# Three layer norms applied by ScalarE instead of VectorE, and the block of zero rows issued later on the sync queue

## The chip, the core and the metric

The kernel runs on one core of one Trainium2 chip. The metric is the time of one execution on the device in microseconds (us); three executions of the kernel before took 5779.48, 5787.94 and 5789.49 us, so the median is 5787.94 us. The engines are TensorE (PE, its weight loads PEld), VectorE (DVE), ScalarE (ACT), GpSimd (POOL) and SyncE (SP), which here only issues transfers.

## The reference

The input x holds 32 batches of 100 rows by 256 columns; each batch has a context of 1444 rows. Four sublayers follow one another, each with its residual:

```
x = x + cross_attention_0(layernorm(x), ctx)          # 16 heads of 16
x = x + lookup_ffn(layernorm(x))                      # 688 inner, silu gate
x = x + cross_attention_1(layernorm(x), ctx, mask)    # queries and output projection quantised to 8 bit
x = x + mixture_of_experts(layernorm(x))              # 12 experts, 3 per row
layernorm(x) = (x - mean(x)) / sqrt(var(x) + eps)     # per row, no weights
```

Both attentions read the same context with different weights. The mixture routes all 3200 rows, so it starts when the first three sublayers of all batches are done.

## The kernel before, in words

**Two parts.** The first part (the passes) does the two attentions and the lookup FFN for the 32 batches; the second part (from about 4.8 ms on) does the mixture. The change bears on the first part.

**Slots.** The first part is a chain of slots. `slot_a(b)` has as its main job the scores, exponentials and values of attention 0 for batch b, and as its side job the keys, values and row maxima of attention 1 for batch b-1. `slot_b(b)` has attention 1 of batch b-1 as main job and the keys, values and maxima of attention 0 for batch b+1 as side job. Each slot has 48 steps g (`G`), and every engine runs the same list of steps in its own order of instructions. At a step PE does one group of scores (line 671) and one group of values (lines 690 and 692), and, by the tables `CHUNKS`, `MAIN_AT` and `SIDE_AT`, pieces of the keys and values (lines 711 and 716) and units of row maxima (line 738). ACT exponentiates the scores (line 998), POOL forms the low half of the probabilities (line 1203), DVE reduces the maxima (line 1354). PE has two banks for the maxima, so unit u waits for DVE's reduction of unit u-2.

**The chain of small steps.** Beside this, each slot carries steps of a chain at the step numbers in the tables `PE_A`, `PE_B`, `ACT_A`, `ACT_B`, `DVE_A`, `DVE_B`, `POOL_AT`. Slot A prepares the query of batch b+1 (norm `y0`, projection) and finishes attention 1 of batch b-2. Slot B finishes attention 0 of batch b, then norm `y1`, the lookup FFN, norm `y2`, and the quantised query of attention 1. The three norms are built alike: DVE takes statistics (line 1408), mean and variance (line 1413), variance plus eps (line 1416); POOL raises it to the power -0.5 (line 1207, `rstd`); DVE applies both (line 1420, `norm_apply`) at steps 3, 14 and 32. `y0` is turned by PE at step 6 of slot A, `y1` at step 15 of slot B, and `y2` is quantised by DVE from step 33 on (line 1425 and following).

**SP's list.** SP issues the transfers of a slot in a fixed order, each held by a semaphore. Slot A: the query of attention 1 (`load_qhat(1, b-1)`, lines 482 and 484), the context of the next batch, the keys (`load_khat(1, b-1)`, 18 transfers of line 498), then `zero_rows(b-1)` (line 513), the residual input x (line 533), the store of x3 (line 536), the maxima rows of the main job (`load_max(0, b, 1)`, line 506) and those of the side job (`load_max(1, b-1, 0)`). Slot B: `load_qhat(0, b+1)`, x of a later batch (line 548), the context parts to memory (line 464, 1536 KB), x2 (line 554), `load_khat(0, b+1)`, `load_max(1, b-1, 1)`, the context parts back (line 472), x2 out (line 562), `load_max(0, b+1, 0)`.

**Who waits for these.** PE waits for the keys and the query of the side job before its first unit of their maxima, at step 17 (lines 726 and 727), and for the maxima rows before the scores of steps 0 and 24:

```
665            if g % (G // 2) == 0:
666                te.wait_ge(m_rows[g // (G // 2)][l], 16 * 2 * (b + 1))
726                te.wait_ge(qhat_ready[l], 16 * 8 * (b + 1))
727                te.wait_ge(khat_ready[l], 16 * 18 * (b + 1))
```

**Zero rows.** The mixture scatters its rows into `xd_dram`, whose unused slots must hold zeros. `zero_rows` writes 345 rows of 1 KB per batch from a tile with three partitions (lines 509 to 513). The scatter waits for all 32 of them on POOL, after the passes.

Of the kernel before, what the change touches and what calls it, by code (L numbers as in the profile page):

```python
# [73 lines left out]
ACT_A = {'q0T': 7, 'q0N': 10, 'o1T': 13}  # L74
ACT_B = {'oT': 9, 'y1T': 15, 'ffn0': 21, 'ffn1': 23, 'ffn2': 26, 'q1T': 37, 'q1N': 44}
# [101 lines left out]
def program(nc, a, out, ctx, sem, sems):  # L177
# [57 lines left out]
    rstd = sb(p1, "rstd", [S, 1], F32)  # L235
# [128 lines left out]
    ln_rstd = {k: sem(f"ln_rstd_{k}") for k in ("q0", "ffn", "q1")}  # L364
    steps = ("oT", "wo", "y1T", "ffn0", "ffn1", "ffn2", "down", "q1T", "q1", "q1N",
# [4 lines left out]
    dv = {k: sem(f"dv_{k}") for k in ("y1", "h0", "h1", "h2", "x1", "x2", "q1i", "q1n", "q1lo", "o1i", "x3", "y0", "q0n", "q0lo")}  # L370
# [5 lines left out]
    e_in = sem("e_in")  # L376
# [45 lines left out]
    def _(sp):  # L422
# [92 lines left out]
        def slot_a(b):  # L515
            side, post, prep = b - 1, b - 2, b + 1
            if exists(side):
                load_qhat(1, side)
            if exists(prep):
                load_ctx(prep)  # L520
            if exists(side):
                sp.wait_ge(flag_ready, 1)
                flag = sp.value_load(mask_flag[0:1, 0:1], min_val=0, max_val=1)
                hold(sc_done[1], side * G)
                with sp.If(flag > 0):
                    sp.dma_start(mask_sb[:, 0:T], a["mask"][side]).then_inc(mask_ready, 16)
# [82 lines left out]
        for k in range(3):  # L609
            sp.dma_start(b2p[k * E:(k + 1) * E, :], b2_k[:, k, :]).then_inc(e["b2_in"], 16)  # L610
# [27 lines left out]
    def _(te):  # L638
# [253 lines left out]
        te.wait_ge(e_in, 16 * N_SMALL)  # L892
# [9 lines left out]
        te.wait_ge(cst, N_CST)  # L902
# [10 lines left out]
        te.wait_ge(e["b2_in"], 48)  # L913
# [19 lines left out]
        def hidden(t):  # L933
            te.wait_ge(e["yT"], NT + t + 1)
            n = of_tile[t]
            for i in range(HT):
                q = GROUPS * t + i // 2
                if i % 2 == 0 and q >= 4:
                    te.wait_ge(h_done, 2 * E + chunks_of(q - 4))
# [28 lines left out]
        te.wait_ge(cst, N_CST + 3)  # L968
# [16 lines left out]
    def _(ac):  # L985
# [148 lines left out]
        for n in range(NT):  # L1134
            if n % 5 == 0:
                ac.wait_ge(e["routed"], n // 5 + 1)
                nc.scalar.activation(y_rows[:, n:n + 5, 0:D], X[:, n:n + 5, :], ACT.Copy).then_inc(y_hi, 1)
# [43 lines left out]
    def _(po):  # L1181
# [63 lines left out]
        po.memset(tri[:, :], 1.0).then_inc(cst, 1)  # L1245
        po.memset(oh[:, :, :], 0.0).then_inc(cst, 1)
        po.iota(iota_i[:, :], pattern=[[1, CT]], base=0, channel_multiplier=0).then_inc(cst, 1)
        po.wait_ge(cst, 3)

        po.affine_select(out=tri[:, :], in_=tri[:, :], compare_op=ALU.is_gt, fill=0.0, base=0,  # L1250
                         pattern=[[1, 128]], channel_multiplier=-1).then_inc(cst, 1)
        for k in range(3):
            po.wait_ge(cst, 4 + k)
            po.affine_select(out=oh[:, :, :], in_=oh[:, :, :], compare_op=ALU.not_equal, fill=1.0, base=-E * k,
                             pattern=[[-1, E], [0, 128]], channel_multiplier=1).then_inc(cst, 1)
        for c in range(5):
            po.wait_ge(y_hi, c + 1)
            po.tensor_tensor(y_rows[:, 5 * c:5 * c + 5, D:2 * D], X[:, 5 * c:5 * c + 5, :], y_rows[:, 5 * c:5 * c + 5, 0:D],
                             ALU.subtract).then_inc(lo_done, 1)
        for i in range(W_POOL):  # L1260
            n, m = i // 2, i % 2
            po.wait_ge(h_done, i + 1)
# [8 lines left out]
        for t in range(CT):  # L1271
            po.wait_ge(h_done, 2 * E + (t + 1) * HT)
# [4 lines left out]
        for n in range(NT):  # L1277
# [4 lines left out]
            if n == 3:  # L1282
                po.memset(ind, 1.0).then_inc(cst, 1)
                po.wait_ge(cst, N_CST + 1)
                po.affine_select(out=ind, in_=ind, compare_op=ALU.is_ge, fill=0.0, base=0,
                                 pattern=[[128, NT], [-S, B]], channel_multiplier=1).then_inc(cst, 1)
                po.wait_ge(cst, N_CST + 2)
                po.affine_select(out=ind, in_=ind, compare_op=ALU.is_ge, fill=0.0, base=S - 1,
                                 pattern=[[-128, NT], [S, B]], channel_multiplier=-1).then_inc(cst, 1)
# [3 lines left out]
    def _(ve):  # L1293
# [148 lines left out]
        def chain_a(b, g):  # L1442
            post, prep = b - 2, b + 1
            if exists(prep):
# [7 lines left out]
                if g == DVE_A["apply"]:  # L1452
                    norm_apply(x_q, "q0", prep).then_inc(dv["y0"], 1)
# [28 lines left out]
        def chain_b(b, g):  # L1482
# [19 lines left out]
            if g == DVE_B["apply"]:  # L1502
                norm_apply(x1, "ffn", b).then_inc(dv["y1"], 1)
# [38 lines left out]
        L_POST0, L_POST1 = 27 - 9, 10  # L1542
# [89 lines left out]
        ve.wait_ge(e_in, 16 * N_SMALL)  # L1632
# [7 lines left out]
        ve.wait_ge(cst, 3)  # L1640
# [100 lines left out]
        ve.wait_ge(cst, N_CST + 3)  # L1741
# [17 lines left out]
N_CST = 7  # L1759

# [38 lines left out]
```

## Time and profile before

| | before |
|---|---|
| median of 3 runs | 5787.94 us |
| profiled execution, its own time | 5800.47 us |
| its span in the profile | 5798.7 us |
| PE busy | 4561.5 us, 79% |
| DVE busy | 3722.6 us, 64% |
| POOL busy | 3127.6 us, 54% |
| ACT busy | 2474.3 us, 43% |
| mean share of the 16 transfer engines on SP's queue | 32.0% |
| mean granted clock of PE | 0.869 |

No engine is busy all the time. The busy share is a mean over stages with different limits, so what a step costs is read where the next engine waits for it: in the list of waits, in the timeline of one slot pair, and in tables of stretches that give each engine's busy time, PE's granted clock and the share of the transfer engines. A slot pair lasts about 141 us; the one between 2358 and 2499 us (slot A to 2425.9) stands for the others.

### The profile page before, as it was taken

The numbers are of one execution on the slowest core, as the hardware profiler recorded it, in microseconds if no ns is written. First come the engines' busy times: TensorE is split into PE (matmuls) and PEld (weight loads), VectorE is DVE, ScalarE is ACT, GpSimd is POOL, SyncE is SP. The second block draws the span as 40 slices with busy tenths as digits, with TensorE's granted clock in tenths as the row PEclk, the third lists the DMA queues.
The fourth block names the chain that finished last, engine by engine and source line by source line (L and its number), as shares of the span: only waits on it lengthen the run. The fifth ranks groups of instructions, "written<-read, shape, count | busy, mean of one in ns | idle before, by whom it ended". The sixth has DMA issues, their size and how long they took to land.

```text
span 5798.7 us, 125240 instructions
## 1 busy us (share of the span) xinstructions
PE 4561.5 (79%) x48185; PEld 3300.5 (57%) x48185; DVE 3722.6 (64%) x6751; ACT 2474.3 (43%) x5133; POOL 3127.6 (54%) x3450
## 2 busy tenths in 40 slices
PE   2368888888888888888888888888888874199993
PEld 1236666666666666666666666666666643066662
DVE  6957777777777777777777777777777756211113
ACT  0334555444544445445544554455544433122220
POOL 1516666666666666666666666666666646611115
PEclk7579999999999899989998998999989885599995
DMA  3253333334433333333333333343443322411113
GB/s 78 93 116 75 75 75 75 76 76 85 81 81 78 77 76 75 79 75 79 75 79 75 75 75 76 81 84 78 81 79 76 65 35 81 150 38 38 40 38 94
DMA packets 394204, 440.23 MB, mean 76 GB/s; under 512 B 103164, under 2 KB 369748, under 8 KB 389524
## 3 DMA queue, kind: packets, MB, share of 16 engines
q1 hardware_dynamic: 382900, 394.03, 32.0%
q10 hardware_dynamic: 3520, 18.48, 1.1%
q0 software_dynamic: 7200, 19.67, 1.0%
q8 instruction: 398, 6.52, 0.5%
q14 instruction: 186, 1.52, 0.1%
HBM read 177.39 MB, written 92.57 MB: 47 GB/s over the span
## 4 chain that ended last, share of the span: by engine, by line
PE 47%; DVE 26%; POOL 10%; DMA 6%; issue 5%; SPq 4%; ACT 2%; DVEq 0%; POOLq 0%; ACTq 0%
DVE mx L1354 9%; PE bank L738 7%; POOL rest L1203 7%; PE bank L716 6%; PE bank L941 6%; PE bank L671 6%; PE bank L711 5%; DMA qhat<-m_parts 4%; PE bank L690 4%; PE bank L955 3%; PE bank L806 3%; DVE y L1420 3%; PE bank L755 2%; PE bank L692 2%; DVE k_parts L1382 2%
## 5 line engine op out<-in xcount | busy, mean ns | idle before, releaser
L1203 POOL TENSOR_TENSOR rest<-probs 128x400 bf16<-128x400 f32 x3072 | 2741.5, 910 | 1824.2 <-ACT probs L998 1819.6
L1354 DVE TENSOR_REDUCE mx<-bank 100x1 f32<-100x482 f32 (+1 forms) x3072 | 1907.8, 651 | 795.1 <-PE bank L738 786.0
L998 ACT ACTIVATE probs<-bank 128x400 f32<-128x400 f32 x3072 | 1517.8, 504 | 1930.0 <-PE bank L671 1888.7
L738 PE MATMUL bank<-khat,qhat 128*100 128x482 bf16 (+1 forms) x3072 | 1211.9, 420 | 488.1 <-DVE mx L1354 401.0
L671 PE MATMUL bank<-qhat,khat 128*128 128x200 bf16 x6144 | 1128.4, 269 | 208.8 <-DMA qhat<-m_parts 199.7
L690 PE MATMUL bank<-v_mem,probs 128*128 128x33 bf16 (+1 forms) x12288 | 1209.4, 184 | 73.4 <-POOL rest L1203 65.5
L692 PE MATMUL bank<-v_mem,rest 128*128 128x33 bf16 (+1 forms) x12288 | 1178.6, 179 | 0.0
L690 PEld LDWEIGHTS bank<-v_mem,probs 128*128 128x128 bf16 (+1 forms) x12288 | 971.5, 100 | 260.0 <-POOL rest L1203 136.6
L692 PEld LDWEIGHTS bank<-v_mem,rest 128*128 128x128 bf16 (+1 forms) x12288 | 877.0, 100 | 65.3 <-issue 0.5
L671 PEld LDWEIGHTS bank<-qhat,khat 128*128 128x128 bf16 x6144 | 585.4, 107 | 498.6 <-issue 274.8
L738 PEld LDWEIGHTS bank<-khat,qhat 128*100 128x100 bf16 x3072 | 361.4, 128 | 666.0 <-DVE mx L1354 562.3
L716 PE MATMUL bank<-wv,c_parts 128*128 128x256 bf16 x4608 | 693.1, 292 | 1.7 <-DVE v_mem L1386 1.5
L711 PE MATMUL bank<-c_parts,wk 128*128 128x512 bf16 x2304 | 633.3, 386 | 23.0 <-DVE c_parts L1392 12.2
L716 PEld LDWEIGHTS bank<-wv,c_parts 128*128 128x128 bf16 x4608 | 482.9, 107 | 107.6 <-issue 9.9
L1274 POOL TENSOR_TENSOR arena<-arena 128x640 bf16<-128x640 f32 x86 | 107.7, 1253 | 518.5 <-ACT arena L1168 518.5
L1168 ACT ACTIVATE arena<-bank,b1a 128x128 f32<-128x128 f32 x430 | 139.7, 365 | 563.4 <-PE bank L941 562.9
L1382 DVE SCALAR_TENSOR_TENSOR k_parts<-bank,bk,k_parts 128x512 bf16<-128x512 f32 x384 | 285.0, 742 | 136.1 <-ACT k_parts L1014 136.1
L1720 DVE COPY arena<-bank 128x256 f32<-128x256 f32 x86 | 36.5, 425 | 518.8 <-PE bank L955 518.8
L941 PE MATMUL bank<-arena,w1a 128*128 128x128 bf16 x2580 | 359.2, 234 | 2.2
L711 PEld LDWEIGHTS bank<-c_parts,wk 128*128 128x128 bf16 x2304 | 218.6, 101 | 159.2 <-DVE k_parts L1382 14.8
L1021 ACT ACTIVATE v_mem<-bank 128x512 bf16<-128x512 f32 x384 | 239.4, 623 | 160.5 <-PE bank L716 144.5
L941 PEld LDWEIGHTS bank<-arena,w1a 128*128 x2580 | 245.1, 97 | 107.2 <-issue 6.9
(242 smaller groups left out, 4202.2 us busy)
## 6 DMA issues: line engine op xcount, KB each, us to landing
khat<-k_parts SPq DMA_DIRECT2D x1152, 128.0 KB, 6.1
c_dram<-c_parts SPq DMA_DIRECT2D x32, 1536.0 KB, 6.4
c_parts<-c_dram SPq DMA_DIRECT2D x96, 512.0 KB, 4.1
ctx_t<-in_ctxT SPq DMA_DIRECT2D x32, 1444.0 KB, 6.3
v_mem<-in_mask ACTq DMA_DIRECT2D x32, 564.1 KB
arena<-in_w SPq DMA_DIRECT2D x24, 640.0 KB, 5.8
xd_dram<-zeros SPq DMA_DIRECT2D x32, 345.0 KB
arena<-xd_dram SPq DMA_DIRECT2D x86, 128.0 KB, 2.1
```

Of the source, the lines that this page charges most:

```text
L671: last = te.matmul(o, khat[l][:, j, (t + n) * 128:(t + n + 1) * 128], qhat[l][:, j, :, :].rearrange("p s q -> p (s q)"), start=not masked, ...
L690: te.matmul(o, pb[0:r, 2 * c + 1:2 * c + 256:2], v, start=(t + n == 0 and s == 0), stop=False, skip_group_check=True)
L692: last = te.matmul(o, rest[0:r, g % 4, c:c + 128], v, start=False, stop=(t + n == KT - 1), skip_group_check=True)
L711: last = te.matmul(kv_bank[i % 2][:, :], wk[l][:, pw, k, s * 128:s * 128 + 128], c_parts[:, pc, k, c * 512:c * 512 + 512], start=(n == 0), ...
L716: last = te.matmul(kv_bank[i % 2][:, half * D:(half + 1) * D], c_parts[:, pc, k, t * 128:t * 128 + 128], wv[l][:, pw, k, :], start=(n == 0 ...
L738: te.matmul(o, qhat[l][:, j, s, :], khat[l][:, j, c * MC:c * MC + n], start=not masked, stop=True).then_inc(m_mm[l], 1)
L941: last = te.matmul(hid_at(t, i), w1a[:, n, pw, k * HID + i * 128:k * HID + i * 128 + 128], yTt[t % 2][:, (2 * py + k) * 128:(2 * py + k + ...
L998: nc.scalar.activation(probs[:, g % 4, 0:4 * S], sc_bank[g % 2][:, 0:4 * S], ACT.Exp).then_inc(exp_done[l], 1)
L1021: nc.scalar.activation(vhat[l][:, t:t + 2, :, 0:HD], kv_bank[i % 2][:, :].rearrange("p (n h d) -> p n h d", n=2, h=H), ACT.Copy).then_inc( ...
L1203: po.tensor_tensor(rest[:, g % 4, 0:4 * S], probs[:, g % 4, 0:4 * S], hi, ALU.subtract).then_inc(res_done[l], 1)
L1354: ve.tensor_reduce(mx3[:, h, s * 4 + jj, c:c + 1], mx_bank[u % 2][0:S, 0:min(MC, T - c * MC)], AX.X, ALU.max).then_inc(m_red[l], 1)
L1382: ve.scalar_tensor_tensor(k_parts[:, s, 1, c * 512:c * 512 + 512], kv_bank[i % 2][:, :], bk[l][:, s:s + 1], k_parts[:, s, 0, c * 512:c * 5 ...
```

## The change

Each of the three norms gets its own column of `rstd` and of a new tile `shift`. DVE no longer applies the norm; at the same steps (3, 14, 32) it computes shift = -mean * rstd, one value per row. ACT gets a step (`normed`) at 4 in slot A and at 14 and 32 in slot B, which waits for `shift` and writes y = rstd * x + shift, 100 x 256, as an Identity activation with a scale and a bias per row. DVE waits for `y2` before the first piece of the quantisation. `zero_rows` moves in SP's list from behind the keys of slot A to the end of slot A's list, behind `load_max(1, b-1, 0)`. The remaining lines put four semaphores of the second part (`e_in`, `b2_in`, `cst`, `y_hi`) onto ones that exist already, with the counts raised to match (`N_PRO` = 5); four new semaphores stand in the passes (one per norm for `shift`, and one for `y2`).

```
-ACT_A = {'q0T': 7, 'q0N': 10, 'o1T': 13}
-ACT_B = {'oT': 9, 'y1T': 15, 'ffn0': 21, 'ffn1': 23, 'ffn2': 26, 'q1T': 37, 'q1N': 44}
+ACT_A = {'y0': 4, 'q0T': 7, 'q0N': 10, 'o1T': 13}
+ACT_B = {'oT': 9, 'y1': 14, 'y1T': 15, 'ffn0': 21, 'ffn1': 23, 'ffn2': 26, 'y2': 32, 'q1T': 37, 'q1N': 44}
-    rstd = sb(p1, "rstd", [S, 1], F32)
+    rstd = sb(p1, "rstd", [S, 3], F32)
+    shift = sb(p1, "shift", [S, 3], F32)
...
@@ SP, slot_a
                 load_khat(1, side)
-                zero_rows(side)
...
                 load_max(1, side, 0)
+                zero_rows(side)
...
@@ ACT
+        def normed(key, src, b, done):
+
+            ac.wait_ge(ln_shift[key], b + 1)
+            nc.scalar.activation(y[:, :], src[:, :], ACT.Identity, scale=rstd[:, ln_col[key]],
+                                 bias=shift[:, ln_col[key]]).then_inc(done, 1)
+
         def chain_a(b, g):
             post, prep = b - 2, b + 1
+            if exists(prep) and g == ACT_A["y0"]:
+                normed("q0", x_q, prep, dv["y0"])
...
+            if g == ACT_B["y1"]:
+                normed("ffn", x1, b, dv["y1"])
+            if g == ACT_B["y2"]:
+                normed("q1", x2, b, dv["y2"])
...
@@ POOL
-            po.tensor_tensor(rstd[:, :], veps[:, :], half_neg[0:S, 0:1], ALU.pow).then_inc(ln_rstd[key], 1)
+            po.tensor_tensor(rstd[:, ln_col[key]], veps[:, :], half_neg[0:S, 0:1], ALU.pow).then_inc(ln_rstd[key], 1)
...
@@ DVE
-        def norm_apply(src, key, b):
+        def norm_shift(key, b):
             ve.wait_ge(ln_rstd[key], b + 1)
-            return ve.tensor_scalar(y[:, :], src[:, :], mv[:, 0:1], rstd[:, 0:1], ALU.subtract, ALU.mult)
+            ve.scalar_tensor_tensor(shift[:, ln_col[key]], mv[:, 0:1], -1.0, rstd[:, ln_col[key]],
+                                    ALU.mult, ALU.mult).then_inc(ln_shift[key], 1)
...
-                    norm_apply(x_q, "q0", prep).then_inc(dv["y0"], 1)
+                    norm_shift("q0", prep)
...
-                norm_apply(x1, "ffn", b).then_inc(dv["y1"], 1)
+                norm_shift("ffn", b)
...
-                ln(lambda: norm_apply(x2, "q1", b))
+                norm_shift("q1", b)
             for i in range(3):
                 if g == DVE_B[f"k{i}"]:
+                    if i == 0:
+                        ve.wait_ge(dv["y2"], b + 1)
                     quantise(ln, y, dv["q1i"], i)
```

## Rows read from the trace of the kernel before

**Rows 1.** Chain that ended last, by line, from the page.

```profile
DVE mx L1354 9%; PE bank L738 7%; POOL rest L1203 7%; PE bank L716 6%; PE bank L941 6%; PE bank L671 6%; PE bank L711 5%; DMA qhat<-m_parts 4%; PE bank L690 4%; PE bank L955 3%; PE bank L806 3%; DVE y L1420 3%; PE bank L755 2%; PE bank L692 2%; DVE k_parts L1382 2%
```

**Rows 2.** Stretches of one slot pair: length, busy per engine, clock, transfer share, GB/s.

```profile
2358.00:2391.50 33.50, 31.39 (x357) 22.13 (x355) 29.36 (x59) 19.16 (x38) 21.01 (x26) 1.00 0.68 134
2391.50:2399.40 7.90, 0.06 (x2) 0.05 (x2) 1.21 (x3) 0.00 (x0) 1.59 (x2) 0.63 0.12 26
2399.40:2425.90 26.50, 24.06 (x295) 17.32 (x295) 19.79 (x35) 16.24 (x33) 21.86 (x24) 0.85 0.01 2
2425.90:2456.00 30.10, 25.35 (x262) 17.14 (x262) 22.63 (x38) 14.14 (x28) 15.45 (x19) 0.94 0.72 144
2456.00:2499.00 43.00, 39.05 (x455) 32.06 (x454) 30.38 (x59) 20.68 (x45) 26.76 (x32) 0.84 0.14 41
```

**Rows 3.** Waits over the whole span: us in total, times, longest.

```profile
PE bank L671 <- DMA qhat<-m_parts: 199.7, 64, 8.4
PE bank L738 <- issue: 71.6, 32, 13.6
```

**Rows 4.** Timeline of SP, slot A: start, us, instruction, count.

```profile
2365.14 16.03 SPq L498 DMA_DIRECT2D khat<-k_parts  x18
2381.21 0.84 SPq L513 DMA_DIRECT2D xd_dram<-zeros  x1
2382.10 4.13 SPq L533 DMA_DIRECT2D x_res<-in_x  x1
2386.68 2.98 SPq L536 DMA_DIRECT2D x_dram<-x  x1
2389.77 2.94 SPq L506 DMA_DIRECT2D qhat<-m_parts  x1
```

**Rows 5.** Stretch of 2 us inside PE's wait, columns as in rows 2.

```profile
2396.00:2398.00 2.00, 0.00 (x0) 0.00 (x0) 0.00 (x0) 0.00 (x0) 0.00 (x0) 0.50 0.12 27
```

**Rows 6.** Timeline of PE, scores of step 24 in slot A.

```profile
2399.38 0.49 PE L671 MATMUL bank<-qhat,khat 128*128 128x200 bf16 x2 [7.84 <-DMA qhat<-m_parts]
```

**Rows 7.** Timeline of SP, end of slot A and slot B.

```profile
2423.65 1.44 SPq L506 DMA_DIRECT2D qhat<-m_parts  x2
...
2431.14 0.37 SPq L464 DMA_DIRECT2D c_dram<-c_parts  x1
...
2432.03 13.83 SPq L498 DMA_DIRECT2D khat<-k_parts  x18
```

**Rows 8.** Stretch of 2 us in slot B, columns as in rows 2.

```profile
2450.00:2452.00 2.00, 0.06 (x1) 0.06 (x2) 2.00 (x3) 0.00 (x0) 1.17 (x2) 0.88 0.57 94
```

**Rows 9.** Timeline of PE, first maxima of the side job in slot B.

```profile
2456.11 0.59 PE L738 MATMUL bank<-khat,qhat 128*100 128x482 bf16 x2
```

**Rows 10.** Groups of line 1420: count, busy, mean ns of one, idle before.

```profile
L1420 DVE TENSOR_SCALAR y<-x,mv,rstd 100x256 f32<-100x256 f32 x64 | 142.0, 2218 | 2.3 <-POOL rstd L1207 2.3
L1420 DVE TENSOR_SCALAR y<-x_q,mv,rstd 100x256 f32<-100x256 f32 x32 | 29.0, 907 | 7.5 <-POOL rstd L1207 7.5
```

**Rows 11.** Timelines of POOL, DVE and PE around norm y1.

```profile
2447.89 3.29 POOL L1203 TENSOR_TENSOR rest<-probs 128x400 bf16<-128x400 f32 x4
...
2448.34 2.98 DVE L1420 TENSOR_SCALAR y<-x,mv,rstd 100x256 f32<-100x256 f32 x1
...
2451.94 0.64 PE L738 MATMUL bank<-khat,qhat 128*100 128x480 bf16 x1 [2.34 <-DVE mx L1354]
```

**Rows 12.** Timelines of DVE and ACT around norm y2.

```profile
2480.15 1.55 DVE L1420 TENSOR_SCALAR y<-x,mv,rstd 100x256 f32<-100x256 f32 x1
...
2480.01 0.51 ACT L998 ACTIVATE probs<-bank 128x400 f32<-128x400 f32 x1 [1.14 <-PE bank L671]
```

**Rows 13.** Duration of one, ns min/median/max, of lines 1509, 1511 and 1140.

```profile
L1509 DVE SCALAR_TENSOR_TENSOR hg<-ex,gu x96: 354/357/497, 348.3 to 4708.9; 128x200 f32<-128x200 f32 x96
L1511 DVE TENSOR_TENSOR hbuf<-hg,gu x96: 366/899/986, 348.7 to 4709.3; 128x200 f32<-128x200 f32 x96
L1140 ACT ACTIVATE ytmp<-bank x25: 375/384/387, 4851.7 to 4879.5; 128x256 f32<-128x256 f32 x25
```

More of the change, by code:

```diff
@@ L364, in program @@
     ln_rstd = {k: sem(f"ln_rstd_{k}") for k in ("q0", "ffn", "q1")}
+    ln_shift = {k: sem(f"ln_shift_{k}") for k in ("q0", "ffn", "q1")}
+    ln_col = {k: slice(i, i + 1) for i, k in enumerate(("q0", "ffn", "q1"))}
     steps = ("oT", "wo", "y1T", "ffn0", "ffn1", "ffn2", "down", "q1T", "q1", "q1N",
@@ L368, in program @@
     cp = {k: sem(f"cp_{k}") for k in steps}
-    dv = {k: sem(f"dv_{k}") for k in ("y1", "h0", "h1", "h2", "x1", "x2", "q1i", "q1n", "q1lo", "o1i", "x3", "y0", "q0n", "q0lo")}
+    dv = {k: sem(f"dv_{k}") for k in ("y1", "h0", "h1", "h2", "x1", "x2", "q1i", "q1n", "q1lo", "o1i", "x3", "y0", "y2", "q0n", "q0lo")}
     lk = {k: sem(f"link_{k}") for k in ("post0", "post1", "qprep0")}
     x_q_in, x_res_in, x2_in_s, x2_out, x3_out = (sem(n) for n in ("x_q_in", "x_res_in", "x2_in_s", "x2_out", "x3_out"))
-    e_in = sem("e_in")
     x_io = [sem(f"x_io{i}") for i in range(5)]
@@ L379, in program @@
     got_in = [sem(f"got_in{i}") for i in range(4)]
-    y_hi = sem("y_hi")
     disp = sem("disp")
-    cst = sem("cst")
     tick = sem("tick")
-    e = {k: sem(f"e_{k}") for k in ("var", "routed", "yT_mm", "yT", "logits", "exp", "b2_in", "acc", "small")}
+    e = {k: sem(f"e_{k}") for k in ("var", "routed", "yT_mm", "yT", "logits", "exp", "acc", "small")}
     h_mm, h_done, lo_done = sem("h_mm"), sem("h_done"), sem("lo_done")
@@ L890, in logits @@
             last.then_inc(e["logits"], 1)
-        te.wait_ge(e_in, 16 * N_SMALL)
+        te.wait_ge(attn_weights, 16 * (N_DMA + N_SMALL))
         for n in range(NT):
@@ L901, in _ @@
         logits(NT - 1)
-        te.wait_ge(cst, N_CST)
+        te.wait_ge(pool_pro, N_PRO + N_CST)
         te.wait_ge(e["routed"], AT_SUMS)
@@ L912, in _ @@
         te.wait_ge(e["routed"], AT_PLACES)
-        te.wait_ge(e["b2_in"], 48)
+        te.wait_ge(attn_weights, 16 * (N_DMA + N_SMALL + 3))
         te.sem_inc(tick, 1)
@@ L938, in hidden @@
                 if i % 2 == 0 and q >= 4:
-                    te.wait_ge(h_done, 2 * E + chunks_of(q - 4))
+                    te.wait_ge(h_done, 5 + 2 * E + chunks_of(q - 4))
                 for j, (k, pw, py) in enumerate(TERMS):
@@ L966, in _ @@
         back(CT - 1)
-        te.wait_ge(cst, N_CST + 3)
+        te.wait_ge(pool_pro, N_PRO + N_CST + 3)
         for n in range(NT):
@@ L1136, in _ @@
                 ac.wait_ge(e["routed"], n // 5 + 1)
-                nc.scalar.activation(y_rows[:, n:n + 5, 0:D], X[:, n:n + 5, :], ACT.Copy).then_inc(y_hi, 1)
+                nc.scalar.activation(y_rows[:, n:n + 5, 0:D], X[:, n:n + 5, :], ACT.Copy).then_inc(h_done, 1)
             ac.wait_ge(e["yT_mm"], n + 1)
@@ L1244, in _ @@
             po.tensor_tensor(rst[:, 5 * c:5 * c + 5], veps2[:, 5 * c:5 * c + 5], half_neg[:, 0:5], ALU.pow).then_inc(lo_done, 1)
[L1245 to L1248, printed above, removed]
+        po.memset(tri[:, :], 1.0).then_inc(pool_pro, 1)
+        po.memset(oh[:, :, :], 0.0).then_inc(pool_pro, 1)
+        po.iota(iota_i[:, :], pattern=[[1, CT]], base=0, channel_multiplier=0).then_inc(pool_pro, 1)
+        po.wait_ge(pool_pro, N_PRO + 3)
         po.affine_select(out=tri[:, :], in_=tri[:, :], compare_op=ALU.is_gt, fill=0.0, base=0,
-                         pattern=[[1, 128]], channel_multiplier=-1).then_inc(cst, 1)
+                         pattern=[[1, 128]], channel_multiplier=-1).then_inc(pool_pro, 1)
         for k in range(3):
-            po.wait_ge(cst, 4 + k)
+            po.wait_ge(pool_pro, N_PRO + 4 + k)
             po.affine_select(out=oh[:, :, :], in_=oh[:, :, :], compare_op=ALU.not_equal, fill=1.0, base=-E * k,
-                             pattern=[[-1, E], [0, 128]], channel_multiplier=1).then_inc(cst, 1)
+                             pattern=[[-1, E], [0, 128]], channel_multiplier=1).then_inc(pool_pro, 1)
         for c in range(5):
-            po.wait_ge(y_hi, c + 1)
+            po.wait_ge(h_done, c + 1)
             po.tensor_tensor(y_rows[:, 5 * c:5 * c + 5, D:2 * D], X[:, 5 * c:5 * c + 5, :], y_rows[:, 5 * c:5 * c + 5, 0:D],
@@ L1271, in _ @@
         for t in range(CT):
-            po.wait_ge(h_done, 2 * E + (t + 1) * HT)
+            po.wait_ge(h_done, 5 + 2 * E + (t + 1) * HT)
             full = hid[t % 2].rearrange("p i c -> p (i c)")
@@ L1282, in _ @@
             if n == 3:
-                po.memset(ind, 1.0).then_inc(cst, 1)
-                po.wait_ge(cst, N_CST + 1)
+                po.memset(ind, 1.0).then_inc(pool_pro, 1)
+                po.wait_ge(pool_pro, N_PRO + N_CST + 1)
                 po.affine_select(out=ind, in_=ind, compare_op=ALU.is_ge, fill=0.0, base=0,
-                                 pattern=[[128, NT], [-S, B]], channel_multiplier=1).then_inc(cst, 1)
-                po.wait_ge(cst, N_CST + 2)
+                                 pattern=[[128, NT], [-S, B]], channel_multiplier=1).then_inc(pool_pro, 1)
+                po.wait_ge(pool_pro, N_PRO + N_CST + 2)
                 po.affine_select(out=ind, in_=ind, compare_op=ALU.is_ge, fill=0.0, base=S - 1,
-                                 pattern=[[-128, NT], [S, B]], channel_multiplier=-1).then_inc(cst, 1)
+                                 pattern=[[-128, NT], [S, B]], channel_multiplier=-1).then_inc(pool_pro, 1)
     @block.vector
@@ L1540, in chain_b @@
                 ve.tensor_scalar(mask_flag[:, :], kv_bank[0][0:1, 0:1], 0.0, None, ALU.is_gt).then_inc(flag_ready, 1)
[L1542 removed]
+        L_POST0, L_POST1 = 17, 10
         def slot(main, side, chain, b):
@@ L1631, in _ @@
             link(ve.memset(order[:, i:i + 1], float(E - i)))
-        ve.wait_ge(e_in, 16 * N_SMALL)
+        ve.wait_ge(attn_weights, 16 * (N_DMA + N_SMALL))
         link(ve.memset(b2p[:, :], 0.0))
@@ L1759 @@
 N_CST = 7
+N_PRO = 5
 def kernel(**inputs):
```

12 lines of the change are left out of this document (6 added, 6 removed).

## The prediction

> **What bounds the kernel now.** I read the page first: the chain that ended last changes hands all the time. By line no entry has more than 9%, and two entries touch the change: the transfer of the maxima rows (qhat<-m_parts) with 4% and the norms (y, line 1420) with 3% [rows 1]. So nothing is bound by one engine's throughput; the time lies in hand-overs. The next view was the table of stretches of one slot pair [rows 2]. It shows where PE has nothing: 7.9 us in slot A with PE at 0.06 us busy, and in the first 30.1 us of slot B 25.35 us busy; in the other stretches PE is busy 91 to 94%. The list of waits names the first hole: PE waits 199.7 us in all for the maxima rows, longest 8.4 [rows 3]; per slot A with a zero block (31 of them have scores of attention 0) that is 6.4 us.
>
> The timelines tell why. SP issues the 18 key transfers of slot A, then the zero block in 0.84 us, and from there every issue is slow: 4.13 us, 2.98 us, 2.94 us for transfers that SP issues elsewhere in 0.3 to 0.7 [rows 4, 7]. While PE waits, the transfer share is 0.12 of 16 engines, which is two engines busy, at 27 GB/s [rows 5]. So the zero block runs on few engines and the maxima rows queue behind it: PE starts again at 2399.38 [rows 6], 18 us after the block was issued at 2381.21. I take from this that the block holds its engines for about 17 us (issue to about 2398), and that what is issued later on the same engines lands after it.
>
> **The norms, step by step.** DVE's 64 norms y1 and y2 take 142.0 us and the 32 y0 take 29.0 us [rows 10], together 171. The slot shown has 2.98 for y1 and 1.55 for y2 [rows 11, 12]; y1 starts while POOL runs four operations in a row (2447.89 to 2451.18) and ends 0.1 us after them. Two SBUF operands and one column of output as scalar_tensor_tensor is not in the trace. Bounds: the nearest row is line 1509, the same instruction on two SBUF tiles, 357 ns with 200 columns and hardly ever more; line 1511 right behind it, a tensor_tensor, spreads from 366 to 899 [rows 13]. I take 0.2 us, with 0.9 as the upper end. DVE is thus relieved of 171 - 96 x 0.2 = 152 us (85 at the upper end). ACT gets 96 x 0.38 = 37 us (line 1140, 256 columns, 384 ns [rows 13]; it reads PSUM, so I keep 0.3 to 0.6); ACT has 14.14 us busy of 30.1 and 20.68 of 43.0 in slot B [rows 2] and hides it.
>
> What reaches the end? y0 lies ahead of step 17 of slot A, where PE waits for the keys anyway: 71.6 us in 32 waits of PE at line 738 with no releaser but "issue" [rows 3], and the keys come from SP's 16.03 us list [rows 4]. Worth 0. y1: DVE stands 2.98 us, so no maxima are reduced and PE waits 2.34 us [rows 11]; this goes. But it lies ahead of slot B's step 17, so its worth depends on the keys there (next part). y2 heads a latency chain: before, y2 is there 1.55 us after its start; after, 0.2 + 0.38 + about 0.1 of hand-over, so 0.9 us earlier (0.2 to 1.1), x 32 = -29. The new wait of ACT for shift: behind it stand the exponentials of steps 5, 15 and 33. At y2 ACT had waited 1.14 us for PE before 2480.01 and shift would come at 2480.35, y2's activation then ends by 2480.8 and the next exponential moves from 2480.01 by some 0.8 us at most [rows 12]; PE's scores need it two steps later. I take 0 and keep +0.3 x 32 = +10.
>
> The Trainium skill, SBUF — State Buffer, "Who interferes with whom", states that a DVE instruction with two SBUF inputs contends with a GpSimd instruction that reads SBUF. Line 1511 agrees (median 899 against a minimum of 366) and line 1509 does not (357) [rows 13]. By the rule the shift would take up to 0.9 us like line 1511 and y2 would gain 0.2 instead of 0.9, the sum 22 us more; I go by line 1509.
>
> **The zero block, step by step.** Taken out of the middle of slot A: the 31 waits go, -200 us [rows 3]. PE's clock is 0.50 in the wait [rows 5] and 0.85 on average in the 26.5 us after it, where PE is busy 24.06 [rows 2]; at the full level this work would be shorter by up to 24.06 x 0.15 = 3.6 us, but POOL is busy 21.86 in the same stretch, so I take 1.5 per slot (0 to 3), -46. What is late next there: nothing before 2391.5, when PE arrives; the maxima rows would land some 2.7 us after DVE's copy, about 2390.6.
>
> Put in at the end of slot A: SP issues it behind the two m_parts transfers, at 2425.2 [rows 7]. It then holds its engines for 17 us, to about 2442. Behind it in SP's order stand eight query transfers, x, the 1536 KB of context parts (before at 2431.14), x2 and the 18 key transfers (before from 2432.03, 13.83 us [rows 7]). In the last of them the share falls to 0.57 between 2450 and 2452 [rows 8], so the keys are in at about 2452, 20 us after the context parts began. PE asks for them at 2456.11 [rows 9], without y1's wait at about 2453. Two bounds for the keys after: if only the few engines are behind, they begin their 20 us at 2442 and end at 2462; if SP's own issues are held too (four issues took about 12 us behind the block in slot A, rows 4 and the next m_parts), the context parts go out at about 2444.5 and the keys land at 2465. I take 2464. PE's first side maxima move from 2456.1 to 2464, +7.9 us, and y1's gain disappears in that wait, being ahead of it. PE now stands for 11 us, so the clock falls there as it did in slot A: +1.5 us. There are 30 slots B with keys to load and a block before them: 30 x 9.4 = +282. The two slots B without get y1's gain, 2 x 2.9 = -6. At the end of the passes POOL's scatter waits for all 32 blocks, the last of which is out more than 50 us ahead either way: 0.
>
> The Trainium skill, DMA: Bandwidth & Descriptors, "Why a DMA increments its semaphore by 16 and not by 1", says that the count of engines is the largest k up to 16 that divides the slowest dimensions, and that the lowest-numbered k are used. By this three partitions give three engines, the m_parts transfers use the same three, and key transfers use all 16 and so wait too. The share of 0.12 shows two still busy at that time [rows 5].
>
> **Sum.** -200 - 46 + 282 - 29 - 6 = +1 us on the profiled execution's own 5800.47 us. That execution is 12.5 us above the median of the runs shown, so the forecast for a median is about 5789 us: no change, the stall moves from slot A to slot B and the norms pay for the rest.
>
> **Rivals.**
> (1) The block hides at its new place. For it: the transfer engines are nearly idle just before (share 0.01 in the stretch up to 2425.9 [rows 2]), so 6 of the 17 us are free, and the keys have 4 us to spare. Against it: 6 + 4 is less than 17. If the other engines' work isn't held behind it, -200 - 46 - 29 remain and y1 gives 31 x 2.9 = -90: -365, 5425 us. Half-way (keys at 2457) gives about 5560.
> (2) Slower: SP is held behind the block. Its place is the eight query transfers; each may wait some 3 us as the three did [rows 4], until the block is through at 2442; then five of them, x, the context parts and x2 still have to go out, so the keys start at 2446.5 instead of 2432.03 and land at 2467. Price: 3 us more than in the sum for each of 30 slots, +90: 5880. It makes the kernel slower from keys later than about 2464.4.
> (3) ACT's order costs: the exponentials behind the three new waits delay POOL and PE by 1 us in each: 96 x 1 less y2's gain: about +60, 5850.
> (4) The clock: PE's level in the second half of slot B (0.84 over 43 us with 39.05 busy [rows 2]) rises because the chain behind y2 is shorter; 3 us per slot, 5700.
>
> **Chances.** The moved stall as forecast 0.56, with its own range of 5730 to 5850; rival (1) 0.14, (2) 0.19, (3) 0.05, (4) 0.06. A change under 0.2% (11.6 us) can't be told from none in this kernel. The forecast splits into faster 0.22, same 0.13, slower 0.21; with (1) and (4) on the faster side, and (2) and (3) on the slower but for 0.02, it gives faster 0.42, same 0.15, slower 0.43. Range 5690 to 5875: it leaves out most of (1) and the upper edge of (2).
>
> **What would show it.** Right: no PE wait on qhat<-m_parts at step 24 of slot A and a stretch there of 26 to 27 us instead of 34.4; a wait of PE at line 738 in slot B of 8 to 12 us, before the first maxima on the new keys, 30 times, with a transfer share near 0.12 to 0.19 ahead of it; SP issues of lines 482 and 484 of 2 to 4 us behind the zero block; line 1420's place taken by 96 short operations under 0.4 us; ACT's Identity of 0.38 us. Wrong: slot B no longer than 73 us (then rival 1), or keys issued later than 2446.5 on this slot's clock (rival 2).

## The result, and the profile after

The changed kernel takes 5881.08 us (median of 4 runs, 5874.25 to 5885.56) against 5785.13 for the kernel before on the same chip: 1.0165 times, 95% interval 1.0148 to 1.0183. It is slower by 96 us. The forecast was 5789 with a range up to 5875, so the time lies 6 us outside the range and on the side of rival (2). The profiled execution took 5885.56 us with a span of 5883.8, which is 85 us more than that of before.

Two views of the changed kernel say where the time went. First its list of waits (us in total, times, longest), which answers [rows 3]:

```profile
PE bank L738 <- issue: 392.0, 63, 13.7
...
ACT y L1061 <- DVE shift L1432: 209.0, 65, 7.0
...
PE bank L671 <- DMA qhat<-m_parts: 20.5, 33, 2.6
```

The wait for the maxima rows fell from 199.7 to 20.5 us, and the wait of the side maxima of line 738 rose from 71.6 to 392.0, in 63 places instead of 32. PE won 179 us in slot A and lost 320 in slot B.

Then the stretches of one slot pair, cut as in [rows 2] (length, busy per engine PE, PEld, DVE, ACT, POOL, clock, transfer share, GB/s):

```profile
2396.50:2421.50 25.00, 23.30 (x251) 15.99 (x255) 21.76 (x44) 14.46 (x29) 15.33 (x19) 1.00 0.88 157
2421.50:2431.80 10.30, 8.46 (x99) 6.48 (x97) 6.61 (x15) 4.80 (x10) 4.95 (x7) 0.83 0.24 42
2431.80:2457.10 25.30, 22.90 (x303) 17.00 (x300) 21.51 (x39) 16.41 (x34) 24.87 (x26) 0.93 0.01 2
2457.10:2483.00 25.90, 21.77 (x231) 14.35 (x234) 20.15 (x34) 12.74 (x26) 14.06 (x19) 1.00 0.43 111
2483.00:2499.00 16.00, 5.56 (x49) 4.26 (x47) 3.75 (x10) 2.87 (x6) 2.56 (x3) 0.72 0.77 114
2499.00:2505.00 6.00, 6.00 (x76) 5.08 (x75) 3.04 (x6) 2.70 (x7) 3.01 (x4) 0.90 0.33 91
2505.00:2541.00 36.00, 32.14 (x361) 25.74 (x359) 24.63 (x52) 17.14 (x38) 23.13 (x28) 0.81 0.12 33
```

Slot A has no hole left; its second half (25.30 us) has a clock of 0.93 where it had 0.85. Slot B now has a stretch of 16 us with PE busy for 5.56, clock 0.72 on average.

SP's timeline of the same pair (start, us, instruction, count) answers [rows 4] and [rows 7]:

```profile
2455.16 1.44 SPq L506 DMA_DIRECT2D qhat<-m_parts  x2
2456.64 0.71 SPq L513 DMA_DIRECT2D xd_dram<-zeros  x1
2457.46 10.65 SPq L482 DMA_DIRECT2D qhat<-q_parts  x3
2468.15 1.93 SPq L484 DMA_DIRECT2D qhat<-zeros  x1
2470.13 3.18 SPq L482 DMA_DIRECT2D qhat<-q_parts  x3
...
2474.64 0.37 SPq L464 DMA_DIRECT2D c_dram<-c_parts  x1
...
2475.52 14.30 SPq L498 DMA_DIRECT2D khat<-k_parts  x18
```

and PE's timeline, which answers [rows 9]:

```profile
2495.83 1.01 PE L738 MATMUL bank<-khat,qhat 128*100 128x482 bf16 x2 [10.44 <-issue]
```

The three query transfers behind the zero block take 10.65 us to issue. The first key transfer goes out 20.4 us after the first m_parts issue; before, it was 8.4 us (2423.65 to 2432.03 in [rows 7]). That is 12.0 us later, and PE stands 10.44 us for the keys.

The norms, by group (count, busy, mean ns of one, idle before):

```profile
L1432 DVE SCALAR_TENSOR_TENSOR shift<-mv,rstd 100x1 f32<-100x1 f32 x96 | 106.7, 1112 | 9.7 <-POOL rstd L1219 9.7
L1061 ACT ACTIVATE y<-x,shift,rstd 100x256 f32<-100x256 f32 x64 | 38.3, 599 | 194.8 <-DVE shift L1432 194.8
```

The shift, one number per row, costs 1112 ns on average, more than five times what the forecast took, and ACT's norm 599 ns instead of 380. So DVE's 171 us of norms [rows 10] became 106.7 us of shifts, and y itself isn't there much sooner.

Below, a slot is also told by its steps: the trace has 6144 matmuls of line 671, that is 64 slots of 48 steps of 2, so the start of a step's first one dates the step. Means over slots 3 to 60, in us:

```
                slot A   slot B: steps 0-23   24-47   whole B   keys in   first side maxima
before           68.3        40.4              31.9    72.3      26.7      29.9
after            60.6        51.0              32.2    83.2      38.3      38.4
```

"Keys in" and "first side maxima" (PE's line 738 on the new keys) count from the slot's start.

### The profile page after: what moved, and what is told of

Read it like the earlier page. It is cut to its first block, busy times and chain, and to the rows that moved or that the text cites. A ratio compares the mean times of both kernels' runs of the same rounds, so it can differ in the third digit from the quotient of the medians.

```text
span 5883.8 us, 125120 instructions
## 1 busy us (share of the span) xinstructions
PE 4525.2 (77%) x47969; PEld 3289.1 (56%) x48185; DVE 3661.7 (62%) x6751; ACT 2504.9 (43%) x5229; POOL 3155.5 (54%) x3450
## 3 DMA queue, kind: packets, MB, share of 16 engines
q1 hardware_dynamic: 382900, 394.03, 31.7%
## 4 chain that ended last, share of the span: by engine, by line
PE 52%; DVE 22%; issue 10%; POOL 9%; ACT 3%; DMA 2%; SPq 1%; POOLq 0%; DVEq 0%; ACTq 0%
PE bank L738 9%; DVE mx L1366 8%; PE bank L716 8%; POOL rest L1215 6%; PE bank L671 6%; PE bank L941 6%; PE bank L690 5%; PE bank L711 4%; PE bank L955 3%; PE bank L806 3%; PE bank L692 3%; PE bank L755 2%; DVE k_parts L1394 2%; DVE shift L1432 1%; POOL xd_dram L1281 1%
## 5 line engine op out<-in xcount | busy, mean ns | idle before, releaser
L1215 POOL TENSOR_TENSOR rest<-probs 128x400 bf16<-128x400 f32 x3072 | 2770.9, 921 | 1882.2 <-ACT probs L998 1875.0
L738 PE MATMUL bank<-khat,qhat 128*100 128x482 bf16 (+1 forms) x3072 | 1216.9, 422 | 768.2 <-issue 392.0
L690 PE MATMUL bank<-v_mem,probs 128*128 128x33 bf16 (+1 forms) x12288 | 1206.8, 183 | 67.1 <-POOL rest L1215 60.3
L671 PE MATMUL bank<-qhat,khat 128*128 128x200 bf16 x6144 | 1123.2, 268 | 37.7 <-DMA qhat<-m_parts 20.5
L711 PE MATMUL bank<-c_parts,wk 128*128 128x512 bf16 x2088 | 589.4, 383 | 39.5 <-DVE c_parts L1404 12.1
L1014 ACT ACTIVATE k_parts<-bank,bk 128x512 bf16<-128x512 f32 x384 | 263.9, 687 | 79.7 <-PE bank L711 30.2
```

The source lines that it names most:

```text
L671: last = te.matmul(o, khat[l][:, j, (t + n) * 128:(t + n + 1) * 128], qhat[l][:, j, :, :].rearrange("p s q -> p (s q)"), start=not masked, ...
L690: te.matmul(o, pb[0:r, 2 * c + 1:2 * c + 256:2], v, start=(t + n == 0 and s == 0), stop=False, skip_group_check=True)
L711: last = te.matmul(kv_bank[i % 2][:, :], wk[l][:, pw, k, s * 128:s * 128 + 128], c_parts[:, pc, k, c * 512:c * 512 + 512], start=(n == 0), ...
L738: te.matmul(o, qhat[l][:, j, s, :], khat[l][:, j, c * MC:c * MC + n], start=not masked, stop=True).then_inc(m_mm[l], 1)
L1014: nc.scalar.activation(k_parts[:, s, 0, c * 512:c * 512 + 512], kv_bank[i % 2][:, :], ACT.Identity, bias=bk[l][:, s:s + 1]).then_inc(kv_hi ...
L1215: po.tensor_tensor(rest[:, g % 4, 0:4 * S], probs[:, g % 4, 0:4 * S], hi, ALU.subtract).then_inc(res_done[l], 1)
```

## The experiments

Ratios are to the kernel before on the same chip, with the 95% interval.

**The two halves alone.** Only the move:

```diff
                 load_khat(1, side)
-                zero_rows(side)
...
                 load_max(1, side, 0)
+                zero_rows(side)
```

> The kernel before with the zero block alone moved to the end of slot A's list; the norms stay with DVE. Theory M (the move carries the loss, the norms are worth little): slot A shrinks by 7.7 us as in the changed kernel, slot B grows because the keys land at about +38 us of slot B instead of +26.7; since y1's stall lies ahead of that wait, slot B is as in the changed kernel; total about +90 to +110 us, 5875 to 5895. Rival N (the norms on ScalarE lose and the move is neutral): 5785 to 5800.

Measured: 5870.45 us, 1.0174 (1.0137 to 1.0211). And only the norms, with the zero block left where it was (the change without the lines above):

> The changed kernel with the zero block back behind the keys of slot A. Theory M: the norm change is worth between -45 and 0 us: y1 ends 0.3 us and y2 0.35 us earlier than before (-20 us), and the stall on the maxima rows of slot A stays at about 6 us per slot: 5740 to 5785. Rival N: the waits of ScalarE for shift (209 us in 65 waits in the changed kernel) delay the exponentials and cost 50 us or more: 5835 or above.

Measured: 5710.98 us, 0.9897 (0.9860 to 0.9934). The waits of the move alone, then of the norms alone:

```profile
PE bank L738 <- issue: 323.5, 62, 13.7
...
PE bank L671 <- DMA qhat<-m_parts: 21.1, 33, 3.0
```

```profile
PE bank L671 <- DMA qhat<-m_parts: 193.3, 64, 8.3
...
PE bank L738 <- issue: 76.5, 33, 13.5
```

The move makes the kernel slower by itself; the norms are a gain of 55 to 60 us by themselves, more than the 45 that was expected at most. Multiplied, the two would give 1.0174 x 0.9897 = 1.0069. The whole change has 1.0165, the move alone 1.0174, and their intervals overlap: behind the late block nothing of the norms' gain can be told. The steps show why. With the norms alone slot B's first side maxima come at 27.8 us instead of 29.9, since keys are in at 26.6. With the late block the keys are in at 38.2 (move alone) and 38.3 (whole change), and what PE gains ahead of that only lengthens its wait: 323.5 us without the norms' half, 392.0 with it.

**What the block costs where it stands: spread it.** Its 345 KB were written from 3 partitions with 115 rows each; here they come from 15 with 23 rows each, with the order of before:

```diff
-    zeros3 = sb(p1, "zeros3", [3, NP, S], BF16)
+    zeros3 = sb(p1, "zeros3", [15, NP, S], BF16)
...
-            rows = xd_dram.rearrange("(b p r) d -> b p r d", b=B, p=3)[b]
+            rows = xd_dram.rearrange("(b p r) d -> b p r d", b=B, p=15)[b]
...
-            sp.dma_start(rows, zero.to_broadcast([3, ZERO_ROWS // 3, 2 * D])).then_inc(out_sem, 16)
+            sp.dma_start(rows, zero.to_broadcast([15, ZERO_ROWS // 15, 2 * D])).then_inc(out_sem, 16)
```

> The kernel before, with the zero block written from 15 partitions (23 rows each) instead of 3 (115 rows each), same place in the list, same bytes. Theory M (a few transfer engines hold the block for 17 us and everything behind it on SP's queue waits): the block is through in 3 to 5 us, SP's next issues take 0.3 to 1 us, the wait for the maxima rows in slot A goes, slot A falls from 68.3 to about 61 us: -200 to -250 us, 5540 to 5590. Rival (the number of engines doesn't matter, the 345 KB or the write to memory do): within 20 us of 5785.

Measured: 5532.78 us, 0.9590 (0.9549 to 0.9631). SP's timeline in slot A, then the waits:

```profile
2260.95 1.71 SPq L513 DMA_DIRECT2D xd_dram<-zeros  x1
2262.72 0.47 SPq L533 DMA_DIRECT2D x_res<-in_x  x1
2266.19 0.30 SPq L536 DMA_DIRECT2D x_dram<-x  x1
```

```profile
PE bank L738 <- issue: 64.3, 30, 11.5
...
PE bank L671 <- DMA qhat<-m_parts: 20.9, 33, 2.7
```

The hole of slot A is gone, and slot B gets none (71.8 us). The block lands a median 6.0 us after its issue, and the transfers behind it are issued in 0.47 and 0.30 us where they took 4.13 and 2.98 [rows 4]. So the hold is one of a few engines with a long list each, not of the bytes.

The whole change with the same edit:

> The changed kernel, with the zero block written from 15 partitions. Theory M: no stall in slot A, and in slot B the keys land at about +27 to +29 us instead of +38.3, so slot B falls from 83.2 to about 72: 5520 to 5570, within 30 us of before_k15. Rival (the end of slot A is a bad place whatever the block's width): slot B stays above 78 us, 5700 or more.

Measured: 5597.4 us, 0.9702 (0.9664 to 0.9740): 284 us under the change as it is, yet 65 above before_k15, although it has the norms' half too. The last place is the worse one even for the spread block:

```profile
2321.88 0.89 SPq L513 DMA_DIRECT2D xd_dram<-zeros  x1
2322.87 4.31 SPq L482 DMA_DIRECT2D qhat<-q_parts  x3
```

Here the keys of slot B are in at 29.9 us and PE stands 2.4 us. Slot B takes 73.8 us where about 72 was expected, and the time lies 27 us above the expected range.

**Half the block at each place** (3 partitions as before; the scatter's wait counts 32 x B):

```diff
-                zero_rows(side)
+                zero_rows(side, 0, 57)
...
                 load_max(1, side, 0)
+                zero_rows(side, 57, 115)
```

> The kernel before, the zero block still on 3 partitions but cut in two: 57 rows per partition at the old place, 58 at the new one. Same rows, same few engines. Theory T (each place has a slack of its own, some 9 us early and 10 us late, and only what the 17 us block holds beyond it costs; so the costs aren't in proportion to the rows): the halves hold their engines about 8.5 us each, the wait for the maxima rows goes and the keys of slot B land at +28 to +30, near when PE asks for them: 5530 to 5600. Rival L (a cost per row, the same in each place: -8 us in slot A and +10.5 in slot B halve): about midway between before and zero_late, 5800 to 5840.

Measured: 5629.58 us, 0.9726 (0.9708 to 0.9743), 30 us above the upper end that the theory of a hold with a threshold gave and far below the other. Slot A loses its wait (60.3 us), and slot B's keys are in at 31.4 instead of 26.7. With 58 rows late the keys are 4.7 us late and with 115 rows 11.6: at 17 us for 115 rows, 58 rows hold their engines for 8.6 us and 57 more for 8.4. So some 4 us of the first half's hold fall into idle time of the engines, and of the second half's 6.9 go through to the keys. PE, which asks for the keys 3.2 us after they are in, was left waiting 1.7 and 8.5 us (move alone).

**Another queue.** The block on ACT's queue, at step 46 of slot A (with two waits of ACT, for the zeros at the start and for the blocks at the end):

```diff
+            if exists(b - 1) and g == 46:
+                zero_rows(b - 1)
...
-            sp.dma_start(rows, zero.to_broadcast([3, ZERO_ROWS // 3, 2 * D])).then_inc(out_sem, 16)
+            ac.dma_start(rows, zero.to_broadcast([3, ZERO_ROWS // 3, 2 * D])).then_inc(out_sem, 16)
```

> The kernel before with the zero block (3 partitions) issued at step 46 of slot A on ScalarE's queue instead of SP's. It tells apart why the keys of slot B land 11.5 us later when SP issues it there (zero_late, 5870 us). Theory H (SP's own list is held behind the block: its first query transfers take 3 to 5 us each): with the block on another queue SP's issues take 0.6 us, the keys land at +27 to +31 us in slot B, 5540 to 5620. Rival E (the few transfer engines are busy for 17 us whoever issues, and the keys' share on them comes after): keys at +36 us or later, 5800 to 5870.

Measured: 5987.72 us, 1.0379 (1.0345 to 1.0413), as neither theory had it. The edit changed the order too: ACT came to its step before SP issued the last m_parts transfers.

```profile
2488.28 0.74 ACTq L1062 DMA_DIRECT2D xd_dram<-zeros  x1
...
2488.51 3.47 SPq L506 DMA_DIRECT2D qhat<-m_parts  x2
2492.09 9.01 SPq L482 DMA_DIRECT2D qhat<-q_parts  x3
...
2503.21 0.49 PE L670 MATMUL bank<-qhat,khat 128*128 128x200 bf16 x2 [12.36 <-DMA qhat<-m_parts]
```

The maxima rows, issued 0.2 us behind the block on another queue, reached PE 15 us later, so the time can't be set against the expectation. But two rows decide the question that the run was made for: SP's three query issues take 9.01 us with no zero block in SP's list. The hold comes from the engines that both queues use. In 6 us in which little but the block moves, the transfer share is 0.19 of 16, that is three engines, and PE's clock stands at 0.50, the lower of its two levels:

```profile
2492.00:2498.00 6.00, 0.00 (x0) 0.00 (x0) 0.00 (x0) 0.00 (x0) 0.00 (x0) 0.50 0.19 28
```

**The norms without the block's noise.** The norms' half on top of before_k15, as it is in the change:

> The norms of the changed kernel, the zero block on 15 partitions and early in slot A. Theory P (after_k15 was 65 us over before_k15 because the late block delays the keys of slot B to +29.9 us, where PE is there at 27; the norms themselves gain 2.7 us a pair): slot B 69.0 to 69.8, total 85 to 100 us under after_k15's 5597, 5465 to 5510 beside 5533 of before_k15. Rival (norms on ScalarE lose once the stalls are gone): 5560 or above.

Measured: 5477.52 us, 0.9485 (0.9456 to 0.9514), one per cent under before_k15, as norms_only was under before. Next, the shift as a tensor_scalar that reads the mean as its tile and the scale as its number per row:

```diff
-            ve.scalar_tensor_tensor(shift[:, ln_col[key]], mv[:, 0:1], -1.0, rstd[:, ln_col[key]],
-                                    ALU.mult, ALU.mult).then_inc(ln_shift[key], 1)
+            ve.tensor_scalar(shift[:, ln_col[key]], mv[:, 0:1], rstd[:, ln_col[key]], -1.0,
+                             ALU.mult, ALU.mult).then_inc(ln_shift[key], 1)
```

> As norms_k15, but the shift is computed by tensor_scalar (one tile input, rstd as the per-row scalar, times -1) instead of scalar_tensor_tensor with two tile inputs. Theory S (the 1.11 us mean of shift comes from its second tile input, which waits while POOL works): shift falls to 0.15 to 0.2 us in all 96, y1 is ready 1.9 us and y2 0.45 us earlier, PE's waits for maxima at y1 shrink: 20 to 60 us under norms_k15. Rival (it waits for POOL because it reads what POOL just wrote, whatever the form): shift stays at 1.1 us, same time as norms_k15 within 10 us.

Measured: 5470.35 us, 0.9466 (0.9438 to 0.9493). Its group, and slot B's y1:

```profile
L1432 DVE TENSOR_SCALAR shift<-mv,rstd 100x1 f32<-100x1 f32 x96 | 19.9, 207 | 9.6 <-POOL rstd L1219 9.6
```

```profile
2290.07 0.20 DVE L1432 TENSOR_SCALAR shift<-mv,rstd 100x1 f32<-100x1 f32 x1
```

The shift falls from 1112 to 207 ns, in all 96 (201 to 215), although 92 of them start while POOL is at line 1215. The kernel falls by 7 us, inside the intervals, where 20 to 60 were expected: 87 us of DVE's busy time were worth next to nothing. Slot B's steps 0 to 23 take 37.7 us instead of 38.2, and PE now reaches the keys 0.3 us after they are in, where it had 1.0 to spare; its steps 24 to 47 take 31.7 us instead of 31.4, at a mean clock of 0.829 instead of 0.857. With only y1 on ACT and y0 and y2 back on DVE:

> As norms_ts_k15, but only y1 goes to ScalarE; y0 and y2 are applied by VectorE as before. Theory: y1 carries the gain (VectorE's 2.98 us stall), y2 gives 0.35 us a slot at most since the activation takes 0.60 us and VectorE waits for it: within 20 us of norms_ts_k15. Rival (y0 and y2 matter): 25 us or more slower.

Measured: 5473.49 us, 0.9480 (0.9453 to 0.9508), the same within the intervals. So the gain of the norms' half is y1's; y0 and y2 bring nothing that these runs can tell. The same question was put to the changed kernel, y2 back on DVE and the rest as changed:

```diff
-                norm_shift("q1", b)
+                ln(lambda: norm_apply(x2, "q1", b))
...
-                    if i == 0:
-                        ve.wait_ge(dv["y2"], b + 1)
```

> The changed kernel with y2 applied by VectorE as before (y0 and y1 stay on ScalarE). In the forecast y2 on ScalarE was worth -0.9 us a pair; in norms_only the steps 36 to 48 of slot B took 0.7 us less than before, in the changed kernel 0.2 us more. Theory Y (y2 on ScalarE costs once the block is late): 15 to 30 us under the changed kernel's 5881, near zero_late's 5870. Rival (y2 is worth 0.3 us and the rest is the clock): within 12 us of 5881 or above it.

Measured: 5889.93 us, 1.0177 (1.0159 to 1.0196) against 1.0165 for the change. By the two ratios y2 on ACT is worth some 7 us, inside the intervals, and not 29; it is no cause of the loss.

**A better version.** norms_ts_k15 with the context load of slot A moved behind the keys, ahead of the spread block (which stands behind the keys in norms_ts_k15 too):

```diff
-            if exists(prep):
-                load_ctx(prep)
...
                 load_khat(1, side)
+            if exists(prep):
+                load_ctx(prep)
+            if exists(side):
+                zero_rows(side)
```

> norms_ts_k15 with the context load of slot A (1444 KB) issued behind the keys instead of ahead of them. PE waits 1.85 us a slot for the keys in slot A (landing +28.0, asked for at 26.2). If the context ahead of them is what makes them late, they land at +25 to +26, slot A falls by 2 to 3 us: 5390 to 5440. Rival (the keys are bound by VectorE's low halves and SP's 0.6 us per issue, or the context then comes too late for its split at step 20): 5470 or above.

Measured: 5439.28 us, 0.9396 (0.9378 to 0.9414), the fastest of all, 6.0% under the kernel before. Slot A's keys are in at 27.3 us instead of 28.0, and slot A takes 59.8 us instead of 60.6. The time lies in the expected range, the step behind it does not: keys at 25 to 26 and 2 to 3 us per slot A were expected, so the context ahead of the keys explains only a part of their lateness. Of the 6.0%, 4.1 are the spread block, 1.2 the norms with their cheap shift and 0.7 this order.

## Why the forecast missed, step by step

**Slot A: right.** Forecast -200 for the waits and -46 for the clock, 7.9 us per slot; measured 68.3 - 60.6 = 7.7. The waits fell by 179 us of the 200. In the pair shown the mean clock of the second half rose from 0.85 to 0.93, and over all slots steps 24 to 47 take 25.3 us instead of 26.8, the 1.5 us that were put down for it.

**The hold at the new place: right, and nearly right in size.** The forecast had keys at 2464 instead of 2452, 12 us late; they are 11.6 us late. SP's issues are held (10.65 us for three), and the few engines are why: the run on ACT's queue and the spread block show it. PE's first side maxima were forecast 7.9 us later and are 8.45.

The Trainium skill, DMA: Bandwidth & Descriptors, "Why a DMA increments its semaphore by 16 and not by 1", says that a transfer takes the largest number of engines up to 16 that divides its slowest dimensions; the share of 0.19 in the run on ACT's queue agrees with three engines for three partitions. For 15 partitions the traces show many more than three: the share is 0.78 of 16, over twelve engines, in after_k15 between 2324 and 2326 us, just behind the block's issue. Whether it is 15 isn't read from them.

**The term that was mis-sized: what follows the stall, inside the 282.** The forecast added 1.5 us of clock to each stall. From the first side maxima to step 24 the kernel before takes 40.4 - 29.9 = 10.5 us, the changed one 51.0 - 38.35 = 12.65: 2.15. The experiments give a row of such prices: no stall 10.5 (before_k15), 1.7 us of stall 11.3 (zero_split), 2.4 us 11.6 (after_k15), 8.5 us 12.6 (zero_late). So a short stall already costs near 1 us of restart on top of its length, and a long one some 2. How much of that is the clock, as the forecast took it, and how much the engines starting one after another, these rows don't part. Position and restart together: steps 0 to 23 take 10.6 us more, not 9.4; over 30 slots 36 us more than forecast.

**The term that was wrong: y2, -29.** The step "0.2 + 0.38 + about 0.1 of hand-over, so 0.9 us earlier" failed in both of its durations. The shift beside y2 takes 0.60 and ACT's norm 0.60, so y2 comes some 0.35 us sooner than by 1.55 on DVE [rows 12]:

```profile
2521.92 0.60 DVE L1432 SCALAR_TENSOR_TENSOR shift<-mv,rstd 100x1 f32<-100x1 f32 x1
2523.20 0.42 DVE L1438 TENSOR_REDUCE amax<-y 100x1 f32<-100x256 f32 x1 [0.67 <-ACT y L1061]
```

and steps 24 to 47 of slot B take 32.2 us with y2 on ACT and 32.2 with y2 back on DVE: y2 is worth nothing that shows, where -0.9 us a slot was put. Before the change these steps took 31.9. So +0.3 per slot stands where -0.9 was put, 36 us in 30 slots: 27 are y2's missing gain, and the other 9 aren't y2's. They go with PE's clock: over these steps the mean granted clock is 0.837 in before, 0.818 in the changed kernel and 0.816 with y2 back on DVE. They don't go with the length of the stall: after_k15 stands 2.4 us and has 32.2 us at 0.820, the move alone stands 8.5 and has 31.8 at 0.830. Why the clock is lower there stays open. The two terms and the 0.2 us per slot A make 36 + 36 + 6 = 78 of the 84 us between the sum (+1) and the profiled executions (+85). The medians of the result are 96 us apart, 11 more: the profiled execution of before lay 15.3 us over its 5785.13, that of after 4.5 over its 5881.08. (The forecast knew a median of 5787.94 and so took off 12.5.)

**The shift's price.** The 0.2 us was set below line 1509 (now 1522), the same instruction with two tiles, 357 ns. That line is as short in the trace of after (360 ns), and was still the wrong one to go by. The shift of y1 in the timelines of DVE and POOL:

```profile
2479.40 2.48 POOL L1215 TENSOR_TENSOR rest<-probs 128x400 bf16<-128x400 f32 x3
...
2479.85 2.04 DVE L1432 SCALAR_TENSOR_TENSOR shift<-mv,rstd 100x1 f32<-100x1 f32 x1
```

It ends when POOL's three operations do, as y1 itself did beside four [rows 11]. Of the 96 shifts, the 92 that start while POOL is at line 1215 take 1.15 us on average, the 4 others 0.15. The upper end of 0.9 us in the forecast was too low too: the hold lasts as long as POOL's row of operations, not one of them. y1 was ready 0.3 us sooner and DVE free 0.94 us sooner, and yet slot B's steps 0 to 23 gained 2.1 us in norms_only: PE's wait for the maxima behind y1 fell from 2.34 us [rows 11] to 1.40, and the rest of the gain stands in the two steps behind it and isn't traced to one instruction. The forecast put 2.9 us on it. With the late block all of that goes into the key wait, as the forecast said ("y1's gain disappears in that wait").

The Trainium skill, SBUF — State Buffer, "Who interferes with whom", holds that a DVE instruction with two SBUF inputs contends with a GpSimd instruction that reads SBUF. The forecast went against it by line 1509; the shift's 2.04 us beside POOL and its 207 ns in a form with one tile input agree with the rule. One tile input alone is no shelter, though: line 1420 of the kernel before is a tensor_scalar with one tile of 100x256 and two numbers per row, and it was held too.

```profile
L1420 DVE TENSOR_SCALAR y<-x,mv,rstd x64: 405/2264/4914, 324.7 to 4715.6; 100x256 f32<-100x256 f32 x64
```

Of these 64, the 62 that start while POOL is at line 1203 take 2.28 us on average, the 2 others 0.41. What differs between this form and the 100x1 form that takes 207 ns isn't tested. Why line 1522 escapes, with 365 ns in the 32 cases where POOL is busy at its start, isn't settled by any run here.

**The rivals.** (1) The block doesn't hide: PE's wait at line 738 is five times what it was. (2) gave 5880, the time that came, but not by its own mechanism: it wanted keys issued 14.5 us later and in 15 us later; they are issued 12.0 and in 11.6 us later, and slot B's first half is 10.6 us longer, not 12.4. The agreement in time is the forecast's stall plus two terms that the forecast had wrong. (3) ACT's order costs nothing that shows: y2 taken back makes the changed kernel no faster, nor do y0 and y2 taken back in y1_ts_k15. (4) The clock of slot B's second half did not rise but fell (a mean of 0.818 over steps 24 to 47, 0.837 before).

One thing was weighed too lightly. The forecast's +1 us was a difference of two terms near 250 us each, and two parts of it were priced too low (the restart, the hold of the shift beside POOL); a range of 86 us above the forecast left them too little room.

## What to carry to other kernels

A transfer from few partitions is a long list on few engines: count rows per engine, not bytes, before it is moved about, and spread it first; here that was worth 4% where the move lost 1.7%. When a stall is moved rather than removed, charge its whole length plus a restart at the new place, and take off what was gained ahead of it, for it is lost in the wait. A one-column operation on DVE isn't cheap because it is small: look at what POOL does at that moment, and measure the forms. Here the 100x1 form with one tile input escaped, and the 100x256 tensor_scalar with one tile did not.

## What the runs showed of the hardware

- A 345 KB block of zeros from 3 partitions kept SP at 10.65 us for three issues that take 1.9 us elsewhere, and did so (9.01 us) from ACT's queue too. The same bytes from 15 partitions land a median 6.0 us after their issue.
- A scalar_tensor_tensor of 100x1 on two SBUF tiles takes 0.15 us in the 4 cases where POOL is not at line 1215 when it starts, and 1.15 us on average, up to 2.04, in the 92 others; as tensor_scalar with one tile it takes 0.20 to 0.22 us in all 96. The tensor_scalar of 100x256 takes 0.41 us in 2 cases and 2.28 on average in the 62 beside POOL.
- ACT's Identity with a scale and a bias per row takes 599 ns for 100x256 from SBUF, where line 1140's copy of 256 columns from PSUM takes 384 [rows 13].
